# Int8 weights prepared in the order gate, up, down, in a four-layer transformer kernel on eight cores

### What does this kernel compute?

```python
def _L1_xattn_ref(latents, context, Wq, Wk, Wv, Wo):      # 16 heads, 4 key groups, 96 wide
    hidden = jnp.concatenate([context, latents], axis=1)  # 1857 rows of 512
    q, k, v = latents @ Wq.T, hidden @ Wk.T, hidden @ Wv.T
    ...
    attn = softmax(scores * scale)
    return (attn @ v) @ Wo.T

def _quant_w(W):
    ws = jnp.maximum(jnp.max(jnp.abs(W), axis=1, keepdims=True) / QMAX, 1e-08)
    return jnp.clip(jnp.round(W / ws), -QMAX, QMAX), ws

def _L1_ffn_ref(hidden_states, rmsnorm_weight, Wg, Wu, Wd):   # Wg, Wu 1376 x 512, Wd 512 x 1376
    ...                                                       # rms norm, activations to int8: q, s
    Wgq, wsg = _quant_w(Wg)
    Wuq, wsu = _quant_w(Wu)
    gate = jnp.einsum('td,id->ti', q, Wgq) * s * wsg.T
    up = jnp.einsum('td,id->ti', q, Wuq) * s * wsu.T
    h = jax.nn.silu(gate) * up
    q2, s2 = _quant_act(h)
    Wdq, wsd = _quant_w(Wd)
    return jnp.einsum('ti,di->td', q2, Wdq) * s2 * wsd.T
```

### Which lines change?

The order of the weights becomes gate, up, down. The maximum of the first group is taken by DVE before the opening, and its rounding moves to POOL before the steps. Every other group is rounded half by DVE and half by POOL (before, only pairs were shared, and a down group of 1376 columns was rounded by DVE alone). In the opening, PE takes the first keys before it waits for the first queries, and DVE makes the low part of the last queries after the shift. The shift of the next group is made at the end of step 9 instead of the beginning of step 10, ahead of that step's work on the weights. The last group ends one step later, so that the scales are transposed at step 55 instead of 54. Before the last FFN, PE runs 23 multiplications that nothing reads instead of 17.

```diff
@@ -1201,10 +1201,11 @@
     ROUND = 1.5 * 2.0 ** 23 + BIAS
     NRAW, HB, EVERY = 3, 8, 3
     ROUNDED, TURN, PLACE = 1, 3, 2
+    AHEAD = 1
 
     def __init__(self, nc, stack, norm_w, Wg, Wu, Wd, pool16):
 
-        self.nc, self.W = nc, (Wd, Wg, Wu)
+        self.nc, self.W = nc, (Wg, Wu, Wd)
         I = self.I = Wg.shape[0]
         self.IT = cdiv(I, P)
         self.IP = self.IT * P
@@ -1214,7 +1215,7 @@
         self.wdT = pool16(self.IT * D).rearrange("p (c n) -> p c n", c=self.IT)
         self.raw = sb("raw", [P, self.NRAW, self.IP], F32)
         self.groups, tiles = [], 0
-        for W, dst in zip(self.W, (self.wdT, self.wgT, self.wuT)):
+        for W, dst in zip(self.W, (self.wgT, self.wuT, self.wdT)):
             width = W.shape[1]
             per = self.HB // cdiv(width, P) or 1
             for a, n in chunks(W.shape[0] // P, per) + [(W.shape[0] // P, 0)]:
@@ -1279,7 +1280,7 @@
         sp.dma_start(self.scale_dram, self.rows[:, :]).then_inc(self.s_scales, 16)
         sp.wait_ge(self.s_scales, 16)
         flat, at = self.scale_dram.rearrange("t p -> (t p)"), 0
-        for W, row in zip(self.W, (self.wsd, self.wsg, self.wsu)):
+        for W, row in zip(self.W, (self.wsg, self.wsu, self.wsd)):
             sp.dma_start(row[:, :], flat[at:at + W.shape[0]].partition_broadcast(P)).then_inc(self.s_scales, 16)
             at += cdiv(W.shape[0], P) * P
         sp.dma_start(self.norm_w[:, :], self.given.partition_broadcast(P)).then_inc(self.s_scales, 16)
@@ -1297,39 +1298,43 @@
         dve.wait_ge(self.s_step, self.steps)
 
     def on_dve(self, dve, e):
-        if e in self.begins:
-            g = self.begins.index(e)
-            G = self.groups[g]
-            rows, tiles = G["rows"], slice(G["first"], G["first"] + G["n"])
-            if g == 0:
-                dve.wait_ge(self.s_pad, 1 + self.NRAW)
-            dve.wait_ge(self.s_raw[g % self.NRAW], 16 * (g // self.NRAW + 1))
-            self.step(dve, dve.tensor_reduce(self.wmax[0:rows, tiles],
-                                             self.raw_of(g).rearrange("p (t n) -> p t n", t=G["n"]), AX, ALU.max,
-                                             apply_absolute_value=True))
-            self.step(dve, dve.tensor_scalar(self.wscale[0:rows, tiles], self.wmax[0:rows, tiles], 1.0 / self.QMAX,
-                                             self.FLOOR, ALU.mult, ALU.max))
-            self.step(dve, dve.reciprocal(self.winv[0:rows, tiles], self.wscale[0:rows, tiles]))
-        if e - self.ROUNDED in self.begins:
+        if e in self.begins[self.AHEAD:]:
+            self.maximum(dve, self.begins.index(e))
+        if e - self.ROUNDED in self.begins[self.AHEAD:]:
             g = self.begins.index(e - self.ROUNDED)
             self.rounded(dve, g, 0).then_inc(self.s_wq, 1)
 
+    def maximum(self, dve, g):
+        G = self.groups[g]
+        rows, tiles = G["rows"], slice(G["first"], G["first"] + G["n"])
+        if g == 0:
+            dve.wait_ge(self.s_pad, 1 + self.NRAW)
+        dve.wait_ge(self.s_raw[g % self.NRAW], 16 * (g // self.NRAW + 1))
+        self.step(dve, dve.tensor_reduce(self.wmax[0:rows, tiles],
+                                         self.raw_of(g).rearrange("p (t n) -> p t n", t=G["n"]), AX, ALU.max,
+                                         apply_absolute_value=True))
+        self.step(dve, dve.tensor_scalar(self.wscale[0:rows, tiles], self.wmax[0:rows, tiles], 1.0 / self.QMAX,
+                                         self.FLOOR, ALU.mult, ALU.max))
+        self.step(dve, dve.reciprocal(self.winv[0:rows, tiles], self.wscale[0:rows, tiles]))
+
     def rounded(self, eng, g, n):
         G = self.groups[g]
-        part = self.raw_of(g)[:, n * G["width"]:(n + 1) * G["width"]]
-        return eng.tensor_scalar(part, part, self.winv[0:G["rows"], G["first"] + n:G["first"] + n + 1], self.ROUND,
-                                 ALU.mult, ALU.add)
-
-    def in_pairs(self, g):
-
-        return sum(G["n"] == 2 for G in self.groups[:g + 1])
+        half = G["n"] * G["width"] // 2
+        part = self.raw_of(g)[:, n * half:(n + 1) * half]
+        tile = G["first"] + (n if G["n"] == 2 else 0)
+        return eng.tensor_scalar(part, part, self.winv[0:G["rows"], tile:tile + 1], self.ROUND, ALU.mult, ALU.add)
+
+    def ahead_on_pool(self, pool):
+        for g in range(self.AHEAD):
+            pool.wait_ge(self.s_step, 3 * (g + 1))
+            for n in range(2):
+                self.rounded(pool, g, n).then_inc(self.s_wq1, 1)
 
     def on_pool(self, pool, e):
-        if e - self.ROUNDED - 1 in self.begins:
+        if e - self.ROUNDED - 1 in self.begins[self.AHEAD:]:
             g = self.begins.index(e - self.ROUNDED - 1)
-            if self.groups[g]["n"] == 2:
-                pool.wait_ge(self.s_step, 3 * (g + 1))
-                self.rounded(pool, g, 1).then_inc(self.s_wq1, 1)
+            pool.wait_ge(self.s_step, 3 * (g + 1))
+            self.rounded(pool, g, 1).then_inc(self.s_wq1, 1)
 
     def on_act(self, act, e):
         for k, (g, a, m) in enumerate(self.turns):
@@ -1349,8 +1354,8 @@
             if e == self.turn_at[k]:
                 G = self.groups[g]
                 rows = G["rows"]
-                pe.wait_ge(self.s_wq, g + 1)
-                wait(pe, self.s_wq1, self.in_pairs(g))
+                wait(pe, self.s_wq, g + 1 - self.AHEAD)
+                pe.wait_ge(self.s_wq1, g + 1 + self.AHEAD)
                 if k > 0:
                     pe.wait_ge(self.s_placed, k)
                 else:
@@ -1470,6 +1475,7 @@
             side.clear(pool)
 
             wo1.split(pool, range(wo1.IN_FFN, CO))
+            side.ahead_on_pool(pool)
 
             for e in range(NE):
                 n, buf = L.rows(e % T), e % NP
@@ -1654,23 +1660,26 @@
                 dve.wait_ge(s_vhi, t + 1)
                 low([value_piece(t)], L.sv).then_inc(s_vlo, 1)
 
+            for g in range(side.AHEAD):
+                side.maximum(dve, g)
             for k, turn in enumerate(opening[:JOBS]):
                 take([turn])
                 if k == 0:
                     queries(0)
                 if 2 <= k < 2 + L.NKT:
                     keys(k - 2)
-                if k >= 7 and (k - 7) % 3 == 0:
+                if k in (7, 10):
                     queries(1 + (k - 7) // 3)
             shift(0)
+            queries(G - 1)
             for t in range(TT):
                 values(t)
             for e in range(NE):
                 g, t = divmod(e, T)
-                if t == TS and g + 1 < G:
-                    shift(g + 1)
                 take([turn for turn in plan[e] if turn[0] != "A"])
                 take([turn for turn in plan[e - 1] if turn[0] == "A"])
+                if t == TS - 1 and g + 1 < G:
+                    shift(g + 1)
                 side.on_dve(dve, e)
             take(closing)
             dve.wait_ge(s_y, 1)
@@ -1780,21 +1789,23 @@
             query_ops = [(g, m, o) for g in range(G) for m in range(QPER) for o in range(len(OPS))]
             each = QPER * len(OPS)
             queries(query_ops[:each])
-            pe.wait_ge(s_qhi, 1)
 
             key_ops = [(m, o) for m in range(L.NKT) for o in range(len(OPS))]
             rest, per = query_ops[each:], len(OPS)
+            keys(key_ops[:per])
+            pe.wait_ge(s_qhi, 1)
             pe.wait_ge(late.s_low, len(late.tiles))
-            spread = L.NKT + len(rest) // per
+            spread = L.NKT - 1 + len(rest) // per
             for k, turn in enumerate(opening[:JOBS]):
                 if k == OF_CONTEXT:
 
                     pe.wait_ge(s_klo, L.NKT)
                 take_turn(turn)
-                if k < L.NKT:
-                    keys(key_ops[k * per:(k + 1) * per])
+                if k < L.NKT - 1:
+                    keys(key_ops[(k + 1) * per:(k + 2) * per])
                 elif k < spread:
-                    queries(rest[(k - L.NKT) * per:(k - L.NKT + 1) * per])
+                    at = (k - L.NKT + 1) * per
+                    queries(rest[at:at + per])
                 else:
                     values(0, OPS[len(OPS) * (k - spread) // (JOBS - spread):len(OPS) * (k + 1 - spread) // (JOBS - spread)])
             values(1, OPS)
@@ -1872,7 +1883,7 @@
         whole = lambda bank: psum[:, bank, :].bitcast(I16)
         low = lambda ap: ap.bitcast(F16)[:, 0::2]
         XT, UP, HT, Y = 6, 3, 1, (0, 7)
-        UNUSED, AHEAD = 7, (17, 16)
+        UNUSED, AHEAD = 7, (23, 16)
 
         s_out, s_pad, s_step = sem("out"), sem("pad"), sem("step")
         s_var, s_std, s_xq, s_xT, s_xTc = (sem(n) for n in ("var", "std", "xq", "xT", "xTc"))
```

### Where does the old version spend its time?

The page is one execution under the profiler, slowest core; times in us unless marked ns, Lnnn a source line. Parts: engine busy times, 40 slices in busy tenths (PEclk is TensorE's granted clock), DMA queues, the critical chain, the costliest instruction groups (busy, mean ns, idle before and its releaser), DMA issues.

```text
span 408.9 us, 8226 instructions; the slowest of 8 cores (406.6 to 408.9 us)
## 1 busy us (share of the span) xinstructions
PE 379.1 (93%) x3317; PEld 190.9 (47%) x3317; DVE 289.1 (71%) x460; ACT 256.9 (63%) x390; POOL 222.3 (54%) x261
## 2 busy tenths in 40 slices
PE   5889989999999999999999999899979999999985
PEld 2444723233333333333335556764656666666433
DVE  3779687978797878784015646698978999950454
ACT  2754257876777777768763232536877897998232
POOL 4025034976966577654131385545667888888020
PEclk9998999999999999999999999999999999999989
DMA  7986761011120111210001125410232333201600
GB/s 189 314 169 158 108 187 52 2 52 53 33 72 24 30 53 54 57 46 2 2 3 51 53 73 160 156 28 2 69 94 74 112 99 109 73 0 28 166 0 26
DMA packets 15793, 31.01 MB, mean 76 GB/s; under 512 B 2095, under 2 KB 5449, under 8 KB 15721
## 3 DMA queue, kind: packets, MB, share of 16 engines
q1 hardware_dynamic: 15755, 30.48, 27.0%
HBM read 28.86 MB, written 1.62 MB: 75 GB/s over the span
## 4 chain that ended last, share of the span: by engine, by line
PE 56%; DVE 16%; ACT 15%; DMA 8%; issue 4%; SPq 1%; DVEq 0%; ACTq 0%
PE a_ps L790 10%; ACT a_p L496 8%; PE a_ps L807 7%; PE a_ps L749 5%; PE a_ps L776 5%; DMA a_v<-in_wq 5%; DVE a_mpart L1617 5%; PE a_ps L1759 5%; DMA hT<-in_norm_w 3%; PE a_ps L1775 3%; PE a_ps L831 3%; PE a_ps L811 2%; PE f_ps L1148 2%; PE f_ps L1999 2%; DVE f_wmax L1307 1%
## 5 line engine op out<-in xcount | busy, mean ns | idle before, releaser
L584 DVE TENSOR_REDUCE a_mpart<-a_ps 128x2 f32<-128x1024 f32 x96 | 113.7, 1220 | 18.9 <-PE a_ps L749 17.7
L496 ACT ACTIVATE a_p<-a_ps 128x1024 f32<-128x1024 f32 (+1 forms) x104 | 104.7, 1022 | 32.5 <-PE a_ps L776 30.8
L1477 POOL TENSOR_TENSOR loan<-loan 128x512 f16<-128x512 f32 (+1 forms) x60 | 71.4, 1202 | 25.6 <-ACT loan L1562 25.0
L790 PE MATMUL a_ps<-a_p,a_v 128*32 128x256 f32 (+1 forms) x832 | 66.2, 391 | 0.2 <-ACT a_p L496 0.2
L1759 PE MATMUL a_ps<-a_q,a_k 98*128 98x512 f16 (+1 forms) x180 | 48.9, 379 | 0.2
L1617 DVE TENSOR_REDUCE a_mpart<-a_ps 128x1 f32<-128x512 f32 (+1 forms) x64 | 38.5, 634 | 9.3 <-PE a_ps L1736 8.7
L1561 ACT ACTIVATE loan<-a_ps 128x512 f32<-128x512 f32 (+1 forms) x60 | 36.6, 610 | 12.3 <-PE a_ps L1759 11.6
L1775 PEld LDWEIGHTS a_ps<-a_v,loan 128*128 128x128 f16 (+1 forms) x480 | 36.6, 96 | 15.2 <-ACT a_wo L1551 2.0
L776 PE MATMUL a_ps<-a_q,a_k 64*128 64x512 f16 (+1 forms) x208 | 40.7, 388 | 0.9 <-ACT a_p L496 0.8
L1775 PE MATMUL a_ps<-a_v,loan 128*128 128x194 f16 (+1 forms) x480 | 40.4, 227 | 1.1 <-ACT a_wo L1551 0.6
L749 PE MATMUL a_ps<-a_k,a_q 64*128 64x512 f16 (+1 forms) x224 | 33.8, 334 | 4.2 <-ACT a_p L496 3.2
(11 more groups left out here) (250 smaller groups left out, 619.2 us busy)
## 6 DMA issues: line engine op xcount, KB each, us to landing
a_k<-in_ctxT SPq DMA_DIRECT2D x4, 800.5 KB, 13.5
a_aT<-in_wq SPq DMA_DIRECT2D x12, 256.0 KB, 2.7
a_stage<-in_wo SPq DMA_DIRECT2D x12, 256.0 KB, 2.7
f_raw<-in_Wd SPq DMA_DIRECT2D x4, 688.0 KB, 7.4
f_raw<-in_Wg SPq DMA_DIRECT2D x5, 512.0 KB, 3.6
f_raw<-in_Wu SPq DMA_DIRECT2D x5, 512.0 KB, 3.9
a_v<-in_wq SPq DMA_DIRECT2D x2, 512.0 KB, 13.1
a_v<-in_wo SPq DMA_DIRECT2D x1, 1024.0 KB, 7.1
```

Of the source, the lines that this page charges most:

```text
L496: act.activation(p_buf[0:n, e % NP, :, :], psum[0:n, bank:bank + 2, :], ACT.Exp, scale=float(HD) ** -0.5).then_inc(s_exp, 1)
L584: ins = dve.tensor_reduce(parts[:, :, m], psum[:, bank:bank + 2, 0:ln], AX, ALU.max)
L790: ins = pe.matmul(oT[row:row + VW, :], v_all[0:n, t, s * NG + g, :], p_buf[0:n, e % NP, s, r * QL:(r + 1) * QL], start=t == 0, stop=t == T ...
L1477: pool.tensor_tensor(p16[0:n, buf, 1, :], p32[0:n, buf, :], p16[0:n, buf, 0, :], ALU.subtract).then_inc(s_plo, 1)
```

### How fast was the old version?

| what | us |
|---|---|
| measured, median of 3 (lowest, highest) | 411.68 (409.38, 411.82) |
| the profiled execution, its own time | 410.72 |
| its span, slowest of 8 cores (core 6) | 408.9 |
| spans of the eight cores | 406.6 to 408.9 |
| first score tile of the 60 steps begins (core 6) | 278.81 |
| score tiles of the shift's next groups begin | 300.88, 326.59 |
| two score tiles near the end of the steps begin | 370.95 and 372.12 |
| last product with the values of attention 1 begins | 376.85 |
| the attention's output is added to x, end | 386.03 |

### What did the forecast say?

It took DVE as the limit in the opening and first group, PE as nearly full in groups two and three, and the scales' transfers as the limit before the FFN: -1.5 - 2.3 - 0.3 + 1.2 = -2.9 us, 408.8 us, range 405.6 to 411.8.

### Faster or slower?

Change in run time: +0.71%.

The kernel became slower: 413.76 us (median of 7 runs, 412.88 to 414.99) against 410.54 us (median of 7, 409.38 to 411.82) for the kernel before. The ratio is 1.0071, with a 95% interval of 1.0054 to 1.0089, so about 2.9 us were lost where 2.9 us of gain had been forecast.

A forecast was written before the change was run, and what follows sets the result against it.

The forecast's parts named there:

- The first group of steps gains 2.3 us: First key group of attention 1: DVE, full there, loses a maximum and roundings and shifts earlier; 2.3 us gained, at most 2.6.
- Groups two and three gain 0.3 us: Second and third key groups of attention 1: DVE's load stays nearly the same, so only another 0.3 us is gained.
- PE is busy for over 9.5 of 10 us there: Steps of attention 1, 310 to 320 us: PE is nearly full, given beside the gain of only 0.3 us.
- The opening gains 1.5 us: Opening of attention 1, limited by DVE: filled query wait and later low part, 2.9 us together, of which 1.5 us gained.
- The wait of 1.42 us that was filled on PE: Opening of attention 1: PE's first wait, 1.42 us for the queries, is filled with key products that came later.
- The scales leave one step later and cost 1.2 us: Handover to the last FFN: one step of 1.17 us later, the scales' chain of transfers becomes the limit; 1.2 us lost.
- The 23 unused multiplications instead of 17 change neither the wait nor the clock: Before the last FFN: the longer run of unused multiplications fits in the scales' delay, with no effect on wait or clock.
- POOL's added roundings delay the last products by 1 us: Slower side, in the steps: they give nothing back and POOL's roundings cost 1 us, about 412.4 us; slower by over 1% 0.07.

### Why was the prediction wrong?

**The main cause.** Preparing the weights in the order gate, up, down puts DVE's and ACT's work for them on other steps of attention 1, and PE stands idle for it more often: the 60 steps get longer. With the order alone changed in the kernel before, the steps took 101.0 us instead of 94.8, and the kernel 1.8% more. The whole change took 98.7 us for the steps and 0.7% more (413.76 against 410.54 us); the parts made along with it hid over a third of the order's cost in the steps, and on five of eight cores 1.7 us in the last FFN. PE's work hardly grew: it was busy for 89.6 us of the steps before and 89.9 us after, and idle for 5.2 and 8.8 us.

The order is not the only cost, though. With it put back and everything else of the change kept, the steps took 97.0 us on the cores whose clock did not fall, 2.2 more than before, and the kernel 0.9% more. So the order alone makes the steps longer and so does the rest alone, and putting the order back would not have made the change pay.

Two mechanisms of the order show in the traces. First, the beat: pairs of gate and up begin every third step, and a key group has 15, so from step 0 on they begin at steps 0, 3, 6 of every key group. At step 3 DVE also divides the attention's output. It takes no score maximum for 4.1 us (310.14 to 314.22), and PE, out of banks, stands for 1.88 us. About 1.0 us of these 4.1 is DVE being slower there: the division took 2.4 us, against 1.4 us in the second key group of the kernel before, since POOL was subtracting beside it. With the same order begun one step later the second key group took 25.5 us instead of 27.6 (PE's idle time in it fell from 3.0 to 1.6 us, the rest is work of PE that moved to the next group), about the length it has in the kernel before (25.7), where the four down groups of four steps each had moved the rest to steps 1, 4, 7. But that kernel still took 0.4% more than the one before; its third key group took 27.3 us, 1.6 us more still. Second, down tiles late: each needs two transpositions through one bank, two steps apart. In the last key group, where PE and ACT set the pace, PE waits 0.5 us three times for ACT's placement, and five transpositions and placements stand there instead of three. That group took 21.9 us; with the order put back 19.6. No run takes these transpositions away and keeps the order, so that they cause the 2.3 us is read from the waits, not isolated.

**Point by point.**

- *The first group of steps gains 2.3 us, since DVE loses the first maximum and roundings.* Direction right, a bit too large: the first key group went from 25.18 to 23.42 us, 1.76 us.
- *Groups two and three gain 0.3 us, since the load on DVE stays nearly the same.* This is the step that failed. The load did stay (on the cores compared, DVE was busy 77.8 us over the steps before, 76.2 after), but load isn't what sets the length. On which step the work falls, what stands on DVE just before it, and which engine is full there, does. Groups two and three lost 1.95 and 1.36 us. The last key group, in which down tiles now stand, wasn't counted at all and lost 2.30 us.
- *PE is busy for over 9.5 of 10 us there, so little can change.* That was read from one row, 310 to 320 us. PE being nearly full bounds only what can be gained. It says nothing of what can be lost.
- *The opening gains 1.5 us, part of it because the low part of the last queries hides behind the shift.* Measured 0.28 us. DVE did finish the shift earlier relative to the stage's start, by about 1.6 us, but PE wasn't ready: it still had the values and five unused multiplications to do, and the shift's own product began at 277.73, after them. PE was a second limit just behind DVE. The wait of 1.42 us that was filled on PE came back in part: later in the opening PE waited 0.93, 0.60 and 0.36 us for maxima, where before it had waited 0.49 and 0.42.
- *The scales leave one step later and cost 1.2 us.* Mostly didn't come. They did leave one step later, so that 13.3 us lay between the scales leaving ACT (376.69) and the FFN's first instruction (389.98), against 14.6 before. The forecast took the 14.6 us for the length of the chain of transfers. It was shorter in this execution: on seven of eight cores it was done within the 13.3 us, and only core 6 waited for it, 0.59 us, with 13.85 us in all. Why it was shorter stays open. With everything one step later still, two of eight cores waited 1.58 and 0.80 us, so the limit is real and near.
- *The 23 unused multiplications instead of 17 change neither the wait nor the clock.* Wrong, and the clearest gain outside the steps: in the kernel before PE stood 1.1 to 1.4 us there on every core until DVE had prepared the FFN's input, and on five of eight cores the last FFN ran partly at half clock and took 23.5 us. After, no core did, and it took 21.8 (22.3 on core 6). With the order alone changed and 17 unused multiplications it took 23.5 us on seven cores. Since hardly a delay came from the scales, the longer run reached the FFN's first transposes.
- *On the slower side, POOL's added roundings delay the last products by 1 us.* The slower side came, by another way. With the down tiles rounded on DVE alone and the rest of the change kept, the last key group gained 0.62 us and the third lost 0.36: 0.3 us, a small part of it.

Why the parts other than the order cost 2.2 us in the steps when joined to the old order shows in that run's trace. In the first key group, 0.8 us longer, the earlier shift stands on DVE ahead of a down tile's rounding, and PE waits 2.88 us for that rounding, where before it had waited 1.6 us for the shift. In the third, 1.1 us longer, DVE's division of the output took 2.2 us instead of 1.1 us, with the order of DVE's work as before but beside a rounding and a subtraction on POOL, and PE then waited 1.04 us for a score maximum.

What stays open: no run takes the earlier shift or the shared rounding away by itself with the old order. And no run shows a spacing that keeps the order and removes both mechanisms; moving the output's division by a step, and the second transposition by a step, only moved the waits (from 3.5 us for maxima to 4.2 us for roundings; from 2.0 to 3.6 us for placements).

### What carries over to other kernels?

When side work is woven into a loop, its place in the loop's period counts as much as its amount: write down for each step which engine does what, and look for steps where two long pieces meet on one in-order engine (here 2.4 us of division and 1.6 us of maximum and scale on DVE). A period of the side work that divides the loop's period repeats such a meeting in every round. Before counting a gain from one limit that moves away, look for the engine that ends just behind it; and a stretch where PE is 95% busy may have nothing to win and still much to lose.

### What did the runs show of the hardware?

**DVE is slower while POOL subtracts.** The division of the output is the same instruction in both kernels. In the traces' view of that tile, minimum, median and maximum duration in ns of the kernel after, for the three divisions within the steps, then of the one before, for these three and the last one behind the steps (core 7 of both):

```profile
L1644 DVE TENSOR_TENSOR a_wo<-a_wo x3: 941/991/1486, 310.2 to 361.6; 128x384 f32<-128x384 f32 x3
L1646 DVE TENSOR_TENSOR a_wo<-a_wo,a_rec x3: 1396/1397/1399, 311.3 to 363.1; 128x384 f32<-128x384 f32 x3
```

```profile
L1638 DVE TENSOR_TENSOR a_wo<-a_wo x4: 526/528/1135, 312.2 to 377.3; 128x384 f32<-128x384 f32 x4
L1640 DVE TENSOR_TENSOR a_wo<-a_wo,a_rec x4: 557/702/1396, 312.8 to 377.9; 128x384 f32<-128x384 f32 x4
```

The long forms stand beside subtractions on POOL (in the kernel after POOL subtracts from 309.65 to 313.67 us, and two instructions of the division run from 310.23 to 312.65). Short ones stand where POOL subtracts nothing: at 312.2 us of the kernel before it rounds a weight, and behind the steps it stands still (there the kernel after is as short, 0.53 and 0.56 us). One short form, 0.56 us at 337.47, began 0.1 us before a subtraction on POOL; there POOL took 2.60 us for two subtractions that took 2.27 elsewhere. The Trainium skill's page "GPSIMD Engine Reference", section Specifications, says that POOL's interfaces to SBUF are shared with VectorE and that DVE instructions with two SBUF inputs contend with it; these rows agree, with 0.53 us without a subtraction on POOL and up to 1.49 us beside one. Moving work in time thus also changes what it costs: in the third key group the whole division took 1.1 us in the kernel before and 2.3 us in the kernel after.

**The clock falls on some cores only, for the same idle time.** All eight cores of the kernel after show PE's wait of 1.87 to 1.88 us in the second key group. Behind it the granted clock fell to half on three of them, which cost them 1.15 us (28.77 against 27.62). Core 0, windows with PE's clock third from the end, then core 7, which kept it:

```profile
312.00:314.00 2.00, 1.27 (x7) 0.75 (x8) 2.00 (x3) 0.27 (x1) 1.81 (x2) 0.89 0.00 0
314.00:316.00 2.00, 2.00 (x18) 1.84 (x17) 2.00 (x5) 0.82 (x2) 1.10 (x1) 0.50 0.00 0
```

```profile
314.00:316.00 2.00, 1.03 (x7) 0.59 (x8) 1.95 (x4) 0.03 (x1) 1.71 (x2) 1.00 0.00 0
316.00:318.00 2.00, 2.00 (x25) 1.60 (x24) 2.00 (x5) 1.17 (x3) 0.96 (x2) 1.00 0.00 0
```

In the last FFN of the kernel before it fell in the same way, from 1.00 to 0.50 (2.4 to 1.2 GHz), on core 6, after PE had stood for 1.28 us and, with four transposes between, for 0.7 us more:

```profile
392.00:394.00 2.00, 2.00 (x6) 0.73 (x5) 0.67 (x1) 0.00 (x0) 0.00 (x0) 0.50 0.00 0
```

Of the other seven, which stood for 1.12 to 1.40 us, four lost the clock too. In the kernel after, where only the wait of 0.69 us was left (on core 6 also one of 0.38 us), the clock stayed at 1.00. The Trainium skill's page "TensorE: Matmul & The Clock Gate", section What's actually happening, says that the gate follows how busy the engine has been recently; the trace agrees. A wait of PE can so cost more than its length, and not on every core.
